# Token rows for the residual by indirect transfers on GpSimd instead of a plain load on SyncE

## The edit

The one load of 512 token rows per pair on SyncE becomes four indirect transfers of 128 rows on GpSimd. Each takes its row numbers, one per partition, from a column of a table `token` that GpSimd computes once at the start. The four are issued at beats 92 to 95, in GpSimd's order after `low_qk` and ahead of `add_bo`, `root1` and whatever has a later beat; the first of the four waits for the buffer as the load did. `add_bo` waits for four times as many completions.

```diff
-    load_x=-1520, load_tokens=92, expand=(-190, ...),
+    load_x=-1520, expand=(-190, ...),
...
-    low_x=-675, rotate=(-478, -348), low_qk=(-391, -286), add_bo=502)
+    low_x=-675, rotate=(-478, -348), low_qk=(-391, -286), load_tokens=(92, 93, 94, 95), add_bo=502)
...
+        token = sb("token", [P, BATCHES * TILES], mybir.dt.uint32)
...
         @block.sync
...
-            def load_tokens(p):
-                i = p % 2
-                if p >= 2:
-                    emptied(sp, "project_o", 2 * p - 3, 0)
-                src = x[2 * p:2 * p + 2].rearrange("a (t p) d -> p (a t) d", p=P)
-                sp.dma_start(x_bo[:, i], src).then_inc(x_loaded[i], 16)
...
-                for p, _ in due("load_tokens", beat):
-                    load_tokens(p)
...
         @block.gpsimd
...
             def add_bo(p):
                 i = p % 2
-                pool.wait_ge(x_loaded[i], 16 * (p // 2 + 1))
+                pool.wait_ge(x_loaded[i], 16 * 2 * TILES * (p // 2 + 1))
...
+            def load_tokens(p, k):
+                i = p % 2
+                if p == 0 and k == 0:
+                    pool.wait_ge(token_set, 1)
+                if p >= 2 and k == 0:
+                    emptied(pool, "project_o", 2 * p - 3, 0)
+                t = p * 2 * TILES + k
+                pool.indirect_dma_start(out=x_bo[:, i, k, :], out_offset=None, in_=x.rearrange("b q d -> (b q) d"),
+                                        in_offset=bass.IndirectOffsetOnAxis(ap=token[:, t:t + 1], axis=0)
+                                        ).then_inc(x_loaded[i], 16)
...
+            pool.iota(token[:], pattern=[[P, BATCHES * TILES]], base=0, channel_multiplier=1).then_inc(token_set, 1)
...
                 for p, w in due("low_qk", beat):
                     if p:
                         low_qk(p, w)
+                for p, k in due("load_tokens", beat):
+                    load_tokens(p, k)
                 for p, _ in due("add_bo", beat):
                     add_bo(p)
```

More of the change, by code:

```diff
@@ L39 @@
 BY_PAIR = dict(
-    load_x=-1520, load_tokens=92, expand=(-190, -179, -167, -156, -145, -134, -122, -111, -100, -89, -77, -66),
+    load_x=-1520, expand=(-190, -179, -167, -156, -145, -134, -122, -111, -100, -89, -77, -66),
     project=(-548, -514, -499, -410), values=-227,
@@ L287, in layer @@
         zeroed = sem("zeroed")
+        token_set = sem("token_set")
         ones_set = sem("ones_set")
```

## What the kernel has to compute

```python
q = (x @ wq + bq).reshape(B, S, 16, 8)         # k, v alike
q = rope(q); k = rope(k)
scores = einsum('bhqd,bhkd->bhqk', q, k) / sqrt(8) + causal
out = einsum('bhqk,bhkd->bhqd', softmax(scores), v)
x1 = layernorm(x + out.reshape(B, S, D) @ wo + bo)

probs = softmax(x1 @ Wg)                        # 8 experts
top_vals, top_idx = top_k(probs, 2)
y = sum_e score_e * (relu(x1 @ W1[e] + b1[e]) @ W2[e] + b2[e])
return layernorm(x1 + y)
```

## Where the time went without the edit

| | |
|---|---|
| median time of 3 runs | 543.11 us (541.93 to 543.95) |
| time of the profiled execution | 546.83 us |
| its span in the trace | 545.1 us |
| TensorE (PE) busy | 451.0 us, 83% |
| VectorE (DVE) busy | 375.8 us, 69% |
| ScalarE (ACT) busy | 323.6 us, 59% |
| GpSimd (POOL) busy | 264.7 us, 49% |
| chain that ended last, shares by engine | PE 43%; DVE 15%; POOL 10%; issue 10%; ACT 9%; SPq 9%; DMA 3% |
| loads of `x_bo` (L385, SyncE) | 8 of 256 KB, 3.0 us median from issue to landing |

### Its profile

One profiled execution on the slowest core, in us unless ns is written; L12 is line 12 of the kernel. 1 busy time (PEld: TensorE's weight loads), 2 busy tenths in 40 slices (PEclk: granted clock), 3 DMA queues, 4 the chain that ended last, 5 costly groups with the idle time before them and its releaser, 6 DMA issues.

```text
span 545.1 us, 9671 instructions
## 1 busy us (share of the span) xinstructions
PE 451.0 (83%) x3524; PEld 305.7 (56%) x3524; DVE 375.8 (69%) x709; ACT 323.6 (59%) x531; POOL 264.7 (49%) x239
## 2 busy tenths in 40 slices
PE   0472889998989985999788999698988989898982
PEld 0341555564555653656454667566766767676761
DVE  0445556876877768587575138788889897979883
ACT  2103334665664745456365557477888888888881
POOL 9011245665664745357334305245645465555553
PEclk9866577999998989799688589799999999999996
DMA  3920322214141320402300802313433424243200
GB/s 88 273 74 0 92 67 49 72 41 118 41 118 41 76 65 1 117 17 72 79 2 7 151 2 55 58 44 117 98 97 79 96 77 112 86 110 96 84 19 20
DMA packets 30271, 39.71 MB, mean 73 GB/s; under 512 B 3824, under 2 KB 14064, under 8 KB 30224
## 3 DMA queue, kind: packets, MB, share of 16 engines
q1 hardware_dynamic: 29744, 38.30, 27.8%
q10 hardware_dynamic: 480, 0.79, 0.5%
HBM read 23.94 MB, written 2.23 MB: 48 GB/s over the span
## 4 chain that ended last, share of the span: by engine, by line
PE 43%; DVE 15%; POOL 10%; issue 10%; ACT 9%; SPq 9%; DMA 3%; ACTq 1%; POOLq 0%; DVEq 0%
PE ps_pv L608 8%; SPq L398 7%; PE ps_max L554 6%; POOL probs L1171 4%; PE ps_max L532 4%; DVE spread L1026 4%; DMA spread<-parts 3%; PE ps_score L485 3%; PE ps_pass L482 3%; PE ps_max L485 2%; PE ps_pass L485 2%; PE ps_max L487 2%; DVE row_max L917 2%; PE ps_max L486 2%; PE ps_score L486 2%
## 5 line engine op out<-in xcount | busy, mean ns | idle before, releaser
L917 DVE TENSOR_REDUCE row_max<-ps_max 128x2 f32<-128x512 f32 (+1 forms) x192 | 126.3, 686 | 59.8 <-PE ps_max L554 59.7
L768 ACT ACTIVATE probs<-ps_score 128x1024 f32<-128x1024 f32 x96 | 98.2, 1023 | 100.6 <-PE ps_score L574 100.3
L1026 DVE TENSOR_TENSOR spread<-probs,spread 128x512 fp32r<-128x512 f32 x128 | 112.9, 893 | 29.1 <-ACT spread L836 28.6
L1153 POOL TENSOR_SCALAR_AFFINE_SELECT probs<-probs 128x512 f32<-128x512 f32 (+1 forms) x96 | 75.8, 794 | 117.3 <-ACT probs L768 117.2
L1171 POOL TENSOR_TENSOR probs<-probs 128x512 f32<-128x512 f32 x56 | 87.7, 1566 | 84.4 <-DVE probs L1038 84.4
L829 ACT ACTIVATE probs<-ps_max,b_sb 128x512 f32<-128x512 f32 x128 | 88.1, 688 | 39.7 <-PE ps_max L487 38.3
L532 PE MATMUL ps_max<-mask_bf,ident_bf 128*128 128x256 bf16 (+1 forms) x192 | 54.2, 346 | 38.9 <-DVE row_max L917 21.8
L836 ACT ACTIVATE spread<-probs 128x512 fp32r<-128x512 f32 x128 | 79.8, 624 | 0.0
L485 PE MATMUL ps_score<-spread,w_high 128*128 128x512 f32 x128 | 54.8, 428 | 19.3 <-DVE spread L1026 18.3
L608 PE MATMUL ps_pv<-probs,v_aug 128*32 128x256 f32 (+1 forms) x1024 | 60.7, 375 | 3.9 <-POOL probs L1153 3.8
L574 PE MATMUL ps_score<-spread 32*128 32x256 f32 (+1 forms) x512 | 59.9, 336 | 2.1 <-ACT probs L768 2.1
(11 more groups left out here) (111 smaller groups left out, 688.8 us busy)
## 6 DMA issues: line engine op xcount, KB each, us to landing
early<-score_rows SPq DMA_DIRECT2D x32, 512.0 KB, 4.9
spread<-parts SPq DMA_DIRECT2D x90, 128.0 KB, 2.7
early<-in_xT SPq DMA_DIRECT2D x8, 256.0 KB, 3.1
x_bo<-in_x SPq DMA_DIRECT2D x8, 256.0 KB, 3.0
out<-probs SPq DMA_DIRECT2D x8, 256.0 KB, 5.2
probs<-in_w SPq DMA_DIRECT2D x1, 1024.0 KB, 5.8
spread<-neg_max SPq DMA_DIRECT2D x64, 4.0 KB
spread<-parts ACTq DMA_DIRECT2D x6, 128.0 KB, 3.7
```

The source lines that it names most:

```text
L768: act.activation(probs[:, n % 2, m * 2 * BANK:(m + 1) * 2 * BANK], ps_score[:].rearrange("p a b -> p (a b)"), ACT.Exp, scale=SCALE).then_i ...
L917: dve.tensor_reduce(out=dst, in_=ps_max[:, bank, :].rearrange("p (g q) -> p g q", q=q), axis=AXIS.X, op=ALU.max).then_inc(max_read[bank], 1)
L1026: dve.tensor_tensor(hid_low[:, u % HIDS, :], hid[:, u % HIDS, :], hid_high[:, u % HIDS, :].bitcast(F32), ALU.subtract).then_inc(hid_split, 1)
```

## On the chip

The edit cost 6.4% of the run time.

The changed kernel took 576.96 us (median of four runs, 576.02 to 579.84) against 542.63 us for the kernel before (median of four, 541.93 to 543.95): a ratio of 1.0639, 95% interval 1.0595 to 1.0682. The profiled execution of the changed kernel took 576.02 us; that of the kernel before lay 4.2 us above its own median, so that the two traces (574.3 and 545.1 us long) differ by 29.2 us where the medians differ by 34.3.

The account below looks back on a forecast made before the run. A relay between in-order engines, none full, was taken as the bound. Holding GpSimd's rotation 4 x 1.29 + 0.2 = 5.4 us, less 1.24 us idle, leaves some 3.6 us per pair; six pairs give 22 us: 565 us, range 552 to 582.

Parts of the forecast that it names:

- SyncE's load was worth nothing: On SyncE, one issue of 0.38 us per pair goes, where its queue is off the chain: worth nothing.
- The price of an issue: On GpSimd, four issues per pair ahead of rotation and rstd, each estimated at 1.29 us, a full tile's time.
- the upper bound: GpSimd's time for a full tile, 1.29 us, taken per issue because each has to name 128 rows.
- The lower bound: GpSimd's shortest operation, 0.71 us; as the price per issue it gave 1.8 us a pair, 554 us.
- What a pair loses: GpSimd holds the rotation 5.4 us; less ScalarE's 1.24 us idle, about 4.1 us; some 3.6 us reach the end.
- The path: From GpSimd's held rotation through ScalarE's exponential to the score banks TensorE fills next; most of 4.1 us reaches the end.
- called that pair free: At the last pair, no rotation stands behind the issues, so it was left out of the six paying pairs.
- the sum of six times 3.6 us: Over the whole kernel, six pairs losing some 3.6 us each give 22 us, hence 565 us.
- the one dearer case: On GpSimd, an issue of 2 us would give 7 us a pair and 585 us.
- The strongest way out: GpSimd issues in about 0.38 us, 1.7 us a pair, nearly all inside ScalarE's idle: near 544 us; same 0.06.

## Looking back

### Why the prediction came out as it did

The forecast was 565 us in a range of 552 to 582; measured were 577 us, 34 us of loss where 22 were summed.

**The main cause.** The four indirect issues take 5 us of GpSimd's time per pair ahead of two small operations, for which ScalarE and VectorE stand in line, and TensorE behind them: the rotation (the sum of two rotary terms for the next pair) and the rstd (one over the layer norm's standard deviation). Zero fills of the same length at the same place, with the plain load kept and no indirect transfer, took 572.8 us (ratio 1.058, 1.048 to 1.068, against 1.064 for the change); the same four transfers issued behind those two operations took 542.4 us (ratio 1.000, 0.995 to 1.005). So the place in GpSimd's order is the cost; behind the two operations neither the transfers nor GpSimd's added busy time cost anything that the runs resolve.

**That SyncE's load was worth nothing: right.** With the load gone from SyncE and the transfers out of the way, the time was that of the kernel before.

**The price of an issue: right.** It was taken from GpSimd's own operations, 1.29 us as the upper bound, an estimate; the trace shows 0.94 us of work and 0.30 us between two. (The lower bound, 0.71 us, was called GpSimd's shortest operation; its mask operations, such as the one at 142.86 us in the trace of the kernel before, took 0.63.) The Trainium skill ("Perfetto Trace Analysis", section "DMA Instruction — SWDGE (GPSIMD)") says that the shown end of such an instruction is the end of writing descriptors, not of moving data. The trace agrees: 0.94 us on GpSimd, 2.5 us from issue to landing.

**What a pair loses: right where the mean clock stayed.** The prediction put 5.4 us of hold, less 1.24 us of ScalarE's idle time, at 4.1 us and then at 3.6 us per pair. Measured from the residual add whose end the first issue waits for, the next exponential came 3.9 us later than before (7.33 us instead of 3.41), and pairs with equal mean clock were longer by 3.1, 3.5 and 4.3 us.

**The path: only half of it was named.** The prediction followed the rotation through ScalarE and gave the rstd no path of its own. In the trace VectorE waits 5.5 us for the rstd (0.23 before), and its next row maximum starts 4.2 us later than before, measured from the residual add (7.55 us instead of 3.34). Both paths end within 0.2 us of each other in one pair: the first of the two row maxima starts at 156.85 and lasts half of 1.28 us, the exponential ends at 157.63, and TensorE goes on at 157.59. Each alone is enough: with the transfers between rotation and rstd the kernel took 589 us or more, with the rstd ahead of them 589.2 us. This error did not change the size of the hold in the pairs before the last, but it hid that the last pair, which has no rotation behind it, still has an rstd: the prediction called that pair free. There VectorE waits 4.40 us for the rstd, and TensorE for VectorE:

```profile
301.67 0.74 POOL L1166 TENSOR_TENSOR rstd<-var,neg_half 128x2 f32<-128x2 f32 x1
...
303.69 0.28 PE L526 MATMUL ps_max<-mask_bf,ident_bf 128*128 128x256 bf16 x1 [1.71 <-DVE row_max L911]
```

Behind these 1.71 us TensorE was granted half its clock for some 17 us. The stretch of the last pair took 28.9, 35.0 and 36.1 us in the three kernels that held the rstd (the zero fills, the change, the transfers between rotation and rstd) at clocks of 0.90, 0.68 and 0.72. In the three that did not (the kernel before, the transfers behind the two operations, the rstd ahead of them) it took 28.9, 26.1 and 26.0 us at 0.85, 1.00 and 1.00. So the pair was not free in the changed kernel, but its price apart from the clock is left open.

**The step that failed: the sum of six times 3.6 us.** Cut at the residual adds at which a pair's transfers come due, the traces differ by 5.2 us for the first two pairs together, by 5.7, 3.1, 3.5, 6.1 and 4.3 us for the next five and by 6.1 us for the last: 34.0 us where the sum has 21.6. Of the 12.4 us between, 6.1 are the last pair, which the sum puts at nothing. Another 4.6 are the two pairs that lost 5.7 and 6.1 us, where the changed kernel was granted less clock than the kernel before (0.86 for 0.95, 0.81 for 0.86), and 1.6 are the first two pairs, at an equal clock of 0.76, with no cause shown. The prediction counted the wait and left out TensorE's clock behind it. One such pair in the changed kernel, in columns of length, busy us of TensorE, weight loads, VectorE, ScalarE and GpSimd, granted clock, DMA share:

```profile
117.30:119.90 2.60, 0.12 (x1) 0.00 (x0) 0.13 (x2) 0.81 (x2) 2.42 (x3) 1.00 0.14 39
119.90:121.90 2.00, 1.31 (x13) 0.81 (x17) 2.00 (x5) 1.58 (x4) 1.19 (x2) 0.58 0.00 0
121.90:125.90 4.00, 4.00 (x38) 2.26 (x31) 2.49 (x4) 2.17 (x3) 2.54 (x3) 0.50 0.00 0
125.90:127.90 2.00, 2.00 (x23) 1.18 (x21) 1.19 (x3) 1.19 (x3) 1.53 (x2) 0.71 0.00 0
```

TensorE was busy 0.12 us out of 2.60 while GpSimd issued and went through the two operations; then it was granted half speed and worked 6 us without a gap before the clock was back. A pair with an equal mean clock is no exception: in the next one the clock was 0.57 from 157.30 to 161.30 us, behind the same wait, but the kernel before had such a fall of its own later in that pair (0.58 from 164.35 to 168.35 us), and the changed kernel did not. With the rstd ahead of the issues, so that the rotation alone was held, and for longer, the pairs that take 31.1 to 31.3 us in the kernel before fell to a mean clock of 0.75 and took 40.4 to 40.8 us, which is far more than the wait of 4.8 us in one of them.

The clock itself was not changed by an experiment, so its share is read from the rows, and it also moves without the hold: with the transfers behind the two operations, three pairs that had 0.95 each in the kernel before had 1.00, 0.89 and 0.89. What decides how long it stays low is not shown.

That 577 us lay inside the range is owed to the range's width: the one dearer case that the prediction worked out was an issue of 2 us (585 us), not a lower clock or a last pair that costs.

**The strongest way out** (an issue of 0.38 us, as on SyncE) did not come: the shortest issue took 0.94 us. By the prediction's own sum it would have given 546 us, and not 544.

### What to carry to other kernels

An issue on GpSimd is an operation like any other in that engine's order: look for who waits for the next few operations behind it, all of them, and count the hold once for each place, less the idle time that the waiting engine had. Put such issues into gaps behind the operations that others wait for; here that made 34 us into nothing with the same busy time. When a hold reaches TensorE, its wait need not be the whole price: in the pairs here that had a rotation and an rstd behind the issues, waits of 3.2 to 3.4 us went with losses of 3.1 to 6.1 us. Look at the granted clock of the stretch behind the wait before you multiply, and at every pair before you call one free.

### What the runs showed of the hardware

An indirect transfer of 128 rows of 512 bytes held GpSimd for 0.94 us (the first of a kernel 1.48 us), with 0.30 us between two, and landed 2.5 us after its issue; an issue of the plain load of all 512 rows took 0.38 to 0.90 us on SyncE's queue and landed after 3.0 us (medians, where one figure is given).

After a stretch in which TensorE had next to nothing to do, its granted clock fell to half (0.50, 1.2 GHz) and stayed there while it worked on: for about 7 us in one pair of the changed kernel, after 2.6 us with 0.12 us of work, for some 17 us in its last pair, after a wait of 1.71 us, and for about 20 us in one pair where only the rotation was held, after a wait of 4.8 us. The kernel before shows it too: 0.58 for 4 us, after 2 us with 0.53 us of work.

A VectorE operation on two elements per partition (`shift`, from two SBUF tiles) took 1.83 us instead of 0.16 in five pairs when the transfers stood between rotation and rstd. In one of them it started 0.06 us after a GpSimd operation of 0.63 us had started and ended at 161.37, when the GpSimd operation behind that one ended (161.35). The Trainium skill ("SBUF — State Buffer", section "Who interferes with whom") says that a VectorE instruction with two SBUF inputs contends with a GpSimd instruction that reads SBUF, and that the port pair which the two engines share is an exclusive lock. The trace agrees: 0.16 us with GpSimd idle, 0.59 us beside one GpSimd operation of 0.63 us (the last pair of the changed kernel), 1.83 us beside two of 0.63 and 1.25 us.
